# First loads and the PE order of a cross-attention stage in an eight-core decoder kernel

**Trace summary.** The page is one execution under the profiler, slowest core; times in us unless marked ns, Lnnn a source line. Parts: engine busy times, 40 slices in busy tenths (PEclk is TensorE's granted clock), DMA queues, the critical chain, the costliest instruction groups (busy, mean ns, idle before and its releaser), DMA issues.

```text
span 185.4 us, 2700 instructions; the slowest of 8 cores (183.0 to 185.4 us)
## 1 busy us (share of the span) xinstructions
PE 143.3 (77%) x968; PEld 78.6 (42%) x968; DVE 94.2 (51%) x266; ACT 63.8 (34%) x125; POOL 35.2 (19%) x88
## 2 busy tenths in 40 slices
PE   7879997787007998999878868899699996897220
PEld 2655874353002243444334335536497562253010
DVE  1596485350047578876614734322368604337742
ACT  2168669304015269856810012211110111400420
POOL 0051548210004325333001010010152101010001
PEclk9985599999855589999999999969999999999955
DMA  5960022149410000000000499500000000000000
GB/s 116 280 208 0 4 57 80 44 109 260 121 49 0 2 0 0 4 0 4 0 0 4 148 311 305 239 0 0 0 0 4 0 0 0 0 0 4 0 2 14
DMA packets 2923, 10.96 MB, mean 59 GB/s; under 512 B 460, under 2 KB 1757, under 8 KB 2398
## 3 DMA queue, kind: packets, MB, share of 16 engines
q1 hardware_dynamic: 2478, 9.77, 17.8%
q10 hardware_dynamic: 432, 1.02, 2.0%
HBM read 10.33 MB, written 0.46 MB: 58 GB/s over the span
## 4 chain that ended last, share of the span: by engine, by line
PE 51%; issue 14%; DVE 13%; DMA 9%; ACT 5%; POOL 3%; SPq 2%; POOLq 0%; DVEq 0%
DMA kh_buf<-neg_dram 8%; PE bank L697 4%; PE bank L602 4%; PE bank L663 4%; PE act_ring L681 4%; PE bank L514 3%; PE bank L912 3%; PE bank L929 3%; PE act_ring L614 2%; PE act_ring L514 2%; PE act_ring L940 2%; PE bank L549 2%; SPq L451 2%; DVE maxB L1422 2%; DMA k_dram<-kh_buf 2%
## 5 line engine op out<-in xcount | busy, mean ns | idle before, releaser
L514 PE MATMUL act_ring<-identb 128*128 128x512 bf16 x84 | 23.6, 399 | 0.0
L1422 DVE TENSOR_REDUCE maxB<-bank 128x1 f32<-128x512 f32 x32 | 19.9, 684 | 5.7 <-PE bank L663 5.7
L663 PE MATMUL bank<-kh_buf,qv_buf 64*128 64x512 bf16 x32 | 10.4, 454 | 11.5 <-issue 10.8
L1778 POOL TENSOR_TENSOR rstd<-var_eps,minus_half 128x2 f32<-128x2 f32 x6 | 4.2, 697 | 63.3 <-DVE var_eps L1667 36.6
L1124 ACT ACTIVATE sp_buf<-sp_buf,neg_max 128x128 f32<-128x128 f32 (+1 forms) x32 | 11.9, 444 | 6.5 <-DVE neg_max L1401 6.5
L514 PE MATMUL bank<-identb 128*128 128x512 bf16 x44 | 13.4, 426 | 0.4
L514 PEld LDWEIGHTS act_ring<-identb 128*128 128x128 bf16 x84 | 8.0, 102 | 8.3 <-issue 2.7
L1393 DVE TENSOR_TENSOR sp_buf<-bank,rel_q 128x512 f32<-128x512 f32 x12 | 8.1, 684 | 3.8 <-PE bank L602 3.8
L681 PE MATMUL act_ring<-qB,kh_buf 64*128 64x256 bf16 x64 | 9.6, 273 | 0.5 <-ACT sp_buf L1144 0.3
L663 PEld LDWEIGHTS bank<-kh_buf,qv_buf 64*128 64x128 bf16 x32 | 2.2, 96 | 18.5 <-issue 15.9
L602 PE MATMUL bank<-big 32*128 32x128 f32 (+1 forms) x64 | 8.1, 386 | 2.0 <-DVE sp_buf L1393 2.0
(11 more groups left out here) (265 smaller groups left out, 260.0 us busy)
## 6 DMA issues: line engine op xcount, KB each, us to landing
big<-in_light_consts SPq DMA_DIRECT2D x1, 2596.5 KB, 11.9
early<-in_w_light SPq DMA_DIRECT2D x1, 1920.0 KB, 17.0
wr<-in_w_routed SPq DMA_DIRECT2D x1, 1281.0 KB, 17.0
early<-in_w_xattn SPq DMA_DIRECT2D x1, 837.5 KB, 9.8
cst<-in_consts ACTq DMA_DIRECT2D x1, 544.0 KB, 7.0
wf<-in_w_ffn SPq DMA_DIRECT2D x1, 520.0 KB, 14.6
we<-in_w_xa SPq DMA_DIRECT2D x1, 384.5 KB, 9.5
k_dram<-kh_buf SPq DMA_DIRECT2D x1, 384.0 KB, 2.9
```

What stands on the lines that cost most here:

```text
L514: mm(bank[:, 0:512].rearrange("p (k n) -> p k n", n=P), identb[:, :], identb[:, :].rearrange("p (o n) -> p o n", o=1).to_broadcast([P, 512 ...
L663: mm(ps[:, :], qB[rows, b % 2, pair, t * P:(t + 1) * P], kB[rows, b % 2, pair, :], start=True, stop=True).then_inc(dve_full, 1)
L1422: v.tensor_reduce(maxB[:, b, t, 2 * pair + i:2 * pair + i + 1], ps[:, :], AX.X, ALU.max)\
```

**Old kernel.**

| what | value |
|---|---|
| time, median of 3 runs | 190.32 us (188.92 to 191.04) |
| the profiled execution's own time | 187.26 us |
| its span, slowest core (core 4) | 185.4 us (cores 183.0 to 185.4) |
| busy in the span | PE 77%, DVE 51%, ACT 34%, POOL 19% |
| granted PE clock, mean of core 4 | 0.892 of full |
| DMAs | `wr` 1281.0 KB, 17.0 us from issue to landing; `wf` 520.0 KB, 14.6 us |

**Task.**

```python
def _L0_xattn_ref(q, k, v, mask, Wq, bq, Wk, bk, Wv, bv, Wo, bo):   # 16 heads of 8, q (4,256,128), k = v (4,512,128)
    qh = (q @ Wq.T + bq).reshape(Bsz, Sq, H, D).transpose(0, 2, 1, 3)
    ...
    attn = jnp.einsum('bhqd,bhkd->bhqk', qh, kh) * scale
    attn = jnp.where(safe[:, None, None, :], attn, -jnp.inf)
    attn = jax.nn.softmax(attn, axis=-1)
    out = jnp.einsum('bhqk,bhkd->bhqd', attn, vh)
    return out @ Wo.T + bo
...
x = _layernorm(x + _L0_attn_ref(x, ...))
x = _layernorm(x + _L0_xattn_ref(x, ctx_1024, ctx_1024, mask, ...))
x = _layernorm(x + _L0_ffn_ref(x, ...))      # routed block: top-k tokens, attention, gated FFN; weights wr
x = _layernorm(x + _L1_attn_ref(x, ...))
x = _layernorm(x + _L1_xattn_ref(ctx_1024, ctx_1024, x, ...))
x = _layernorm(x + _L1_ffn_ref(x, ...))      # ternary weights made from w1, w2; weights wf
```

**Modification.** In the queue of SyncE, the loads of `wf` and `wr` stand with the first loads, ahead of the wait for the mask, instead of behind the reads of the key stacks. On PE in stage B, the dummy product between the two score products of the second query tile is gone (pairs 2 to 7), the maxima's transposes come behind the second transposed scores, and the contexts are issued key tile by key tile: one ahead of the second transposed scores and one at the end of the step, where both stood at the end.

```diff
--- before.py
+++ after.py
@@ -432,6 +432,8 @@
             sp.dma_start(x0[:, :, :], x.rearrange("(t p) d -> p t d", p=P)).then_inc(ld_x, 16)
             sp.dma_start(wa[:, 3 * P + HPG:ATTN_W], w_attn[:, 3 * P + HPG:ATTN_W]).then_inc(ld_wo, 16)
             sp.dma_start(we[:, :], w_xa1).then_inc(ld_we, 16)
+            sp.dma_start(wf[:, :], w_ffn).then_inc(ld_wf, 16)
+            sp.dma_start(wr[:, :], w_routed).then_inc(ld_wr, 16)
 
 
             sp.wait_ge(mask_ready, 1)
@@ -452,8 +454,6 @@
                 m = PR * i + ROW_MASK
                 sp.dma_start(kB[m:m + 1, 0, :, :], bass.AP(neg_dram, 0, [[0, 1], [0, HP], [1, SK]]))\
                     .then_inc(stacks_ready[0], 16)
-            sp.dma_start(wf[:, :], w_ffn).then_inc(ld_wf, 16)
-            sp.dma_start(wr[:, :], w_routed).then_inc(ld_wr, 16)
 
             sp.wait_ge(xs_ready, 2 * B)
             sp.dma_start(big[:, 0:LC_W], light_consts).then_inc(ld_lc, 16)
@@ -658,8 +658,6 @@
                 for i in range(2):
                     rows = slice(PR * i, PR * (i + 1))
                     ps = for_dve(maxB_ready, 4 * n + 2 * t + i + 1)
-                    if t == 1 and i == 1 and 2 <= n <= 7:
-                        keep_clock(ps, 1)
                     mm(ps[:, :], qB[rows, b % 2, pair, t * P:(t + 1) * P], kB[rows, b % 2, pair, :],
                        start=True, stop=True).then_inc(dve_full, 1)
 
@@ -682,23 +680,22 @@
                               qB2[rows, n % 2, :], start=True, stop=True)
                 last.then_inc(act_full, 1)
 
-            def context_B(m, half):
+            def context_B(m, kt):
 
                 b, g = divmod(m, G)
-                if half == 0:
+                if kt == 0:
                     if g == 0:
                         pe.wait_ge(vB_ready, b + 1)
                     if g % 2 == 0:
                         acc[0] = for_acc(ctx_u_ready, 2 * (B + b) + g // 2 + 1)
                     pe.wait_ge(probsT_ready, PAIRS + HPG * (m + 1))
-                for kt in range(half * KT // 2, (half + 1) * KT // 2):
-                    for i in range(HPG):
-                        h = HPG * g + i
-                        last = mm(acc[0][ROWS * i:ROWS * i + HD + 1, (g % 2) * S:(g % 2 + 1) * S], vB[:, b, kt, h, :],
-                                  probsT_B[(H * b + h) % NPB][:, kt * S:(kt + 1) * S], start=(kt == 0),
-                                  stop=(kt == KT - 1))
-                        if kt == KT - 1:
-                            last.then_inc(probsT_used, 1)
+                for i in range(HPG):
+                    h = HPG * g + i
+                    last = mm(acc[0][ROWS * i:ROWS * i + HD + 1, (g % 2) * S:(g % 2 + 1) * S], vB[:, b, kt, h, :],
+                              probsT_B[(H * b + h) % NPB][:, kt * S:(kt + 1) * S], start=(kt == 0),
+                              stop=(kt == KT - 1))
+                    if kt == KT - 1:
+                        last.then_inc(probsT_used, 1)
 
             def tokens_B(b):
 
@@ -722,6 +719,7 @@
                     queries_B(s + Q_AHEAD)
                 if s == 0:
                     keep_clock(banks[3], WARM[1])
+                m, half = divmod(s - HPG, 2)
                 if 0 <= s < NPAIR:
                     scores_B(s, 0)
                 if 2 <= s < NPAIR + 2:
@@ -730,17 +728,17 @@
                     scores_B(s, 1)
                 if 0 <= s < 2:
                     keep_clock(banks[3], 4)
+                if 0 <= m < B * G - 1:
+                    context_B(m, 2 * half)
+                if 2 <= s < NPAIR + 2:
+                    scores_BT(s - 2, 1)
                 if 1 <= s < NPAIR + 1:
                     maxima_B(s - 1)
-                if 2 <= s < NPAIR + 2:
-                    scores_BT(s - 2, 1)
-
-                m, half = divmod(s - HPG, 2)
                 if 0 <= m < B * G - 1:
-                    context_B(m, half)
+                    context_B(m, 2 * half + 1)
                 if s == NPAIR + 2:
-                    context_B(B * G - 1, 0)
-                    context_B(B * G - 1, 1)
+                    for kt in range(KT):
+                        context_B(B * G - 1, kt)
                 if s == HP - 1:
 
                     pe.wait_ge(wabs_ready, 1)
```

**Estimate beforehand.** Where the change acts, the prediction took the kernel to wait for loads, with steps 2 to 7 filled by PE. Savings of 10 + 2.2 + 1.8 = 14 us from 190.3 gave 176.5 us, range 172.5 to 183.5.

**Effect.** The edit saved 5.4% of the run time.

The changed kernel takes 179.51 us (median of 4 runs, 179.24 to 180.41) where the kernel before took 190.68 us beside it (4 runs, 188.92 to 191.08). The ratio is 0.9457, with a 95% interval of 0.935 to 0.9564: faster by about 5.4%. The profiled executions are a little nearer to each other, 187.26 and 179.24 us (4.3%), and their spans, as a mean of the eight cores, fell from 184.3 to 175.9 us. Beside the experiments, on two chips, the fast runs of the kernel before took 186.5 to 188.8 us, and whether its four runs here were fast or slow ones is not known, so part of the 5.4% may be slow runs.

The account below looks back on a forecast made before the run.

Parts of the forecast that it names:

- two waits, one behind the other: Before cross-attention: VectorE's 11.66 us idle for wf hides the key stacks landing at 52.13 us; about 10 us gained.
- The rival: Stacks land at 52 us anyway, early loads hold up stage A by 6 us: about 193 us; slower by over 1%, 0.03.
- the stacks near 46 us: Key-stack reads, without wf and wr right behind them, land near 46 us, leaving about 10 us of the 10.8 us gain.
- PE hardly stops, so the clock stays up: First two cross-attention steps: clock should not fall, steps of 4.6 us become about 3.5 us, saving 2.2 us.
- the new order of PE: Steps 2 to 7: each loses some 0.3 us until VectorE sets the pace, saving 1.8 us; context order brings little more.

**Why the prediction was right, and where its sum was not.**

In this part "pair 7's step" means the product with `ones` that PE issues in the last of the eight steps of head pairs, and "the stacks" the reads of the keys `kB` that the first scores need.

**Main cause.** The kernel became faster because cross-attention starts 8.0 us sooner (first scores at 47.97 instead of 55.97 us, mean of the cores), and that is the work of the two moved loads. With the loads moved alone the scores started at 47.65 us and the time fell by 3.8% (ratio 0.9621); with the loads put back and only PE's new order left, it fell by 0.6% (0.9941, interval 0.9882 to 1.0, so hardly told from nothing). The 8.0 us are three pieces:

- 4.4 us: VectorE stood at the sums of `wf`, ahead of the first query part in its own program order, until that load landed. With the sums moved behind and the loads left alone, scores started at 51.58 us.
- 1.3 us and 2.3 us: `wf` and `wr` slowed the stack reads ahead of them. With only `wr` left behind the stacks, scores started at 50.29 us; with neither, at 47.97. (The 51.58 us and the 50.29 us come from kernels that also differ in PE's order in cross-attention, which acts only after the first scores.)

**Right: two waits, one behind the other.** The prediction took the first wait from VectorE's 11.66 us of idle time and the second from the landing at 52.13 us, and expected both to give way, as the loads stood behind everything that self-attention needs. Both did. The last issue of the stack reads stayed where it was (between 36.5 and 38.4 us before, 36.8 and 37.7 after), so the early 1801 KB (`wf` and `wr`) cost self-attention nothing that shows. The rival, stacks at 52 us anyway and self-attention held up by 6 us, is excluded: the stacks landed near 48 us, and their last issue did not move.

**Mis-sized: the stacks near 46 us.** They landed at 48. The estimate took 500 of 776 KB by 41 us and went on at that rate. (The six reads and two mask rows add up to 784 KB.) In the changed kernel the rate fell with nothing else in the queue. Stretches of core 6 (us, busy time of PE, PEld, DVE, ACT, POOL; last three columns PEclk, DMA share, GB/s):

```profile
41.00:42.00 1.00, 1.00 (x4) 0.61 (x4) 0.94 (x2) 0.26 (x1) 0.00 (x0) 1.00 0.13 51
42.00:43.00 1.00, 0.77 (x3) 0.30 (x2) 0.22 (x1) 0.97 (x3) 0.00 (x0) 1.00 0.16 66
43.00:44.00 1.00, 0.83 (x4) 0.57 (x5) 0.53 (x2) 0.97 (x4) 0.00 (x0) 1.00 0.12 49
44.00:45.00 1.00, 0.73 (x4) 0.11 (x2) 0.13 (x2) 0.97 (x4) 0.67 (x1) 1.00 0.12 49
45.00:46.00 1.00, 0.00 (x0) 0.00 (x0) 0.41 (x1) 0.97 (x3) 0.57 (x1) 1.00 0.13 42
46.00:47.00 1.00, 0.00 (x0) 0.00 (x0) 0.00 (x0) 0.65 (x2) 0.09 (x1) 1.00 0.04 16
```

From 41 to 46 us the DMA share was 0.12 to 0.16, about that of 2 of 16 engines, at 42 to 66 GB/s, and less after that. The mean rate is no measure of a landing: the last engine is. The kernel before shows the same tail, in a stretch of core 4 in which `wf` had not landed either:

```profile
47.00:48.00 1.00, 0.00 (x0) 0.00 (x0) 0.00 (x0) 0.00 (x0) 0.00 (x0) 1.00 1.06 258
...
51.00:52.00 1.00, 0.00 (x0) 0.00 (x0) 0.00 (x0) 0.00 (x0) 0.00 (x0) 0.50 0.13 53
```

The single packets of the traces say which wait this is. `wf` is 128 packets of 4160 bytes. On each of the eight cores of the kernel before, 112 of them had ended by 45.6 us, and the last 16, which are the share of 2 of 16 engines, ended between 49.1 and 53.0 us, with the last packets of the stacks and behind them. By these counts VectorE's wait for `wf` and PE's wait for the stacks had one source, two late engines. `wf` landed only about a microsecond after the stacks; most of the 4.4 us is the sums and the query parts that VectorE began behind it. Bytes behind the stacks also slowed the stacks' own packets: of those of 8192 bytes that began between 41 and 46 us, one took 0.52 us on average in the kernel before (core 4) and 0.33 us in the changed one (core 6).

Issuing the mask rows ahead of the other reads changed the start by 0.2 us, so it is the reads from `k_dram` that end there. In the Trainium skill, DMA: Bandwidth & Descriptors, the section "Why a DMA increments its semaphore by 16 and not by 1" states that a DMA issued this way runs on the largest number of engines up to 16 that divides the outermost dimension (of size over 1) of both sides, the lowest-numbered ones. The outermost dimension of these reads counts the 8-row groups of a read, 3, 2 or 1 (where it is 1, the 8 rows count); by that rule they run on 3, 2 and 8 engines, and an estimate from the page puts 64, 64 and 8 KB of each half's reads on each of the first two engines, 272 KB of the 784 KB on each. The two engines seen late in both kernels agree with it. No run here spread the reads over more engines, so why two engines are late is argued and not shown.

**Wrong: PE hardly stops, so the clock stays up (2.2 us).** On core 6 PE stopped for 3.3 us, from 44.7 us until the stacks were there, and the granted clock fell to 0.50 (1.2 GHz) again: the four dummy products of the first step took 1.82 us, as before. On every core the clock was low in the first step, and on five of eight also through most of the second. With the stop filled by twelve more dummies the clock stayed at full (2.4 GHz) in seven of eight cores, and from the first scores to pair 7's step it took 26.11 us instead of 28.55. So a saving near 2.2 us was there to be had, and the changed kernel did not get it: the later landing took it away. The Trainium skill's page TensorE: Matmul & The Clock Gate, Part 1, says that the clock is throttled by default and that activity releases it. The trace agrees in the main: idle 3.3 us and then 0.50, filled and then 1.00, but for the one core that fell to 0.50 although PE had waited only 0.97 us.

**Nearly right: the new order of PE (1.8 us).** The steps went from 3.58 to 3.35 us, and over the stage the new order saves 1.5 to 1.8 us between cores of like clock. The prediction had VectorE set the pace in the end; it did not, as PE stayed the busier in the steady steps (4.74 of 5 us from 67 to 72 us on core 6, VectorE 4.17), and a step lost 0.23 us and not 0.3. Behind the last steps the new order costs 0.34 us (8.21 instead of 7.87 us from pair 7's step to the transposes of the contexts), which the prediction did not have. No run parts the dropped dummy from the moved contexts and maxima.

**The sum.** Predicted were 10 + 2.2 + 1.8 = 14 us, 176.5 us. Up to the routed block's token selection the traces give 8.0 + 0.98 - 0.34 = 8.6 us, where 0.98 is 29.53 less 28.55: the order's gain, less what some cores lose as their clock comes back later. The mean spans differ by 8.4 us and the profiled executions by 8.0 us (4.3%), but the medians by 11.2 us (5.4%, interval 4.4 to 6.5%). So of the 14 us the traces miss 5.4: 2.0 of the start, 2.2 of the clock and the rest in the order. That 179.51 us came within 3 us of the forecast is in part luck: some 2.6 us between the medians stand in no trace.

**What to carry to other kernels.**

A wait that an in-order engine spends on data that it needs only later hides the wait of the next engine behind it; look at what ends second, and credit only the distance between the two. A load queued behind a critical one still slows it, so put what has no hurry either well ahead or behind the landing. A load split over few DMA engines holds back whatever is queued behind it on those engines, even when the others are idle. A freed PE kept its clock here only where it was busy nearly up to the new start: count the stop that remains before counting the clock's gain.

**What the runs showed of the hardware.**

- 1281 KB queued behind the stack reads moved their landing from 10.6 to 12.8 us behind the last issue (means of the cores), and with 1801 KB it was 13.9 us.
- With the 784 KB of the stacks alone in the queue, the DMA share was 0.12 to 0.16 from 41 to 46 us (core 6), two engines' worth, at 42 to 66 GB/s, where a load spread wider ran at over 300 GB/s (311 GB/s mean from 95 to 105 us in the changed kernel).
- Of the 128 packets of `wf` queued behind the stack reads in the kernel before, 112 ended by 45.6 us and the last 16 between 49.1 and 53.0 us, on all eight cores.
- After a stop the clock stayed low for different times on cores of one run that did the same work: in the changed kernel it was back at 1.00 by 54 us on core 4 (stop of 2.6 us) and not before 57 us on core 6 (3.3 us), which started their scores at 48.3 and 48.0 us. The difference is worth 2.0 us (27.21 against 29.21 us to pair 7's step).
- Cores 6 and 7 had a mean granted clock of 0.881 in the profiled run after; core 6 ran at 0.81 from 140 to 160 us, with PE busy for 18.0 of those 20 us. In the profiled run before, cores 2, 3, 6 and 7 had means of 0.877 or 0.878. No run here shows what sets that level.
